# A two-layer audio tower on one core: the gate in two halves with the first loop's drain woven into the second, and the turn of u3 and one projection moved

## The chip, the core and the metric

The kernel runs as one program on 1 core of a Trainium2 chip. Its engines work side by side, each through a queue of its own in order: TensorE (PE: matmuls; PEld: the loading of their weights), VectorE (DVE), ScalarE (ACT), GpSimd (POOL) and SyncE (SP, which issues most of the DMAs). They meet only at semaphores. The metric is device time in microseconds (us), as the median of the runs shown.

## The reference: what is computed

32 sequences of 250 steps x 64 channels go through a patch embedding and four residual blocks, each behind a layer norm. Cut to what matters:

```python
h = tok(x)                       # convolutions of 4, 8, 16 steps, averaged, + pos -> (32, 235, 128)
h = h + ssm(layernorm(h))        # diagonal state space: project, scan, project
# layer 0's expert: ONE expert of 16 for each sequence, chosen by its mean
u2 = layernorm(h)
scores = softmax(mean(u2, axis=1) @ Wg + bg); idx = argmax(scores); gate = scores[idx]
h = h + gate * (u2 @ We[idx] + be[idx])
h = h + gated_linear_attention(layernorm(h))   # q, k = relu; a = sigmoid; v; decay a over time
h = h + switch_ffn(layernorm(h))               # token-wise routing, capacity 1.2, 16 experts
```

The gate needs the mean over all 235 steps of a sequence, but of that sequence only.

## The kernel before

All is float32. The 32 sequences are 16 units (`U = 16`) of two (`BU = 2`), so that a unit has 470 tokens. Three stages follow one another.

**First loop** (`units(eng, body, 3)`, L230). Every engine runs its `body(u)` for u = 0 to 18: unit u is convolved (L492 to L505), unit u-1 normalised, projected and scanned (L519 to L548 on PE, `state` L1067 and L1070 on DVE), unit u-2 gets the scan's projection back (`y1`, L523 on PE into bank `psY`, added into `h` by DVE at L1039), its second norm (L530, L542; ACT L775 to L789) and `u2` (L1055). DVE sums `u2` over time for unit u-3 (`msum`, L1044). The last three passes, 16 to 18, only empty this pipeline: no new unit starts. The product that closes a pass on DVE is `dterm` (L1073).

**Gate**, between the loops (PE L563 to L574, DVE L1083 to L1108, one Exp on ACT at L804). PE waits for `msum` of all 16 units, multiplies by `wg`, DVE takes softmax and argmax for 32 rows at once with each step waiting for the one before, PE turns the results, and DVE writes `pick` (the experts' numbers), `gate` and `gbias`. The same piece folds the switch weights into `wvx` and `bvx`. SP then loads the picked experts (`wsel`, L314), and POOL scales them and adds `gbias` into `h` (`scale_weights`, L396 and L398).

**Second loop** (`units(eng, body, 4)`). In pass u, unit u gets its layer-0 expert (`expert_ffn`, eight matmuls in four places, L588 and L589, with the result turned to token rows), ACT copies it to `h` (L839, L840), DVE takes its statistics (L1177), ACT normalises it into `u3t` (L856), PE turns that back to feature rows (L677, bank 6) and ACT copies it to `u3` (L871). Unit w = u-1 is projected: `projection(2, ...)` is a (L628, then Sigmoid on ACT at L823, which needs a table set of its own: L821 and L825 load the sets), then q, k and v. Unit v_ = u-2 grows its attention matrix by levels of 2, 4, ... 64 and across the two tiles: PE `level` and near products (L598, L607), DVE scales `qs` and `k` and merges (L1156, L1162, L1173), the product across tiles is L707, and ACT places the pieces into `attn` (near L866, far L875, cross L880). Unit y = u-3 multiplies `attn` by v (AV, L642 to L645) and DVE divides, adds and routes (`den` L1216, `pay` L1230). Unit z = u-4 is written out (`plain` on ACT, L831; POOL scatters the routed rows into `slots`). PE's order within a pass is written out by hand; before, it is: a of w, AV of y, level 2, the expert of u, level 4, q, level 8, k, level 16, v, level 32, **the turn of u3**, level 64, ranks, near products of w, cross product of v_.

**Experts of layer 1** at the end: rows gathered by expert, two matmuls, and 64 indirect DMAs of POOL that write the result.

A wait is written `need(engine, semaphore, value)`. What comes behind it on the same engine waits too.

Of the kernel before, what the change touches and what calls it, by code (L numbers as in the profile page):

```python
# [22 lines left out]
ALU = mybir.AluOpType  # L23
# [7 lines left out]
P = 128  # L31
B = 32
# [27 lines left out]
HEAD = U * NT * P - NTOK  # L60
ROW = P + 3
# [23 lines left out]
def bass_audio_tower_kernel(nc, ins, slots, out):  # L85
    ctx = ExitStack()
    with ctx:
# [12 lines left out]
        def const(name):  # L100
# [42 lines left out]
        gate = sb("gate", [P, B])  # L143
# [62 lines left out]
        near_ps, far_ps = pair[1], pair[2]  # L206
        rank_ps = near_ps[:, 0, 256:256 + NT * E]
# [8 lines left out]
            gate_pe gate_dve gate_act pick_ready wsel0 wsel1  # L216
# [13 lines left out]
        def units(eng, body, depth):  # L230

            for u in range(U + depth):
                body(u, u % 2)
# [37 lines left out]
        def _(sp):  # L273
# [51 lines left out]
            sp.wait_ge(s["pick_ready"], 1)  # L325
# [32 lines left out]
        def _(pool):  # L358
# [31 lines left out]
            def scale_weights(n):  # L390

                pool.wait_ge(s[f"wsel{n % 2}"], 32 * (n // 2 + 1))
                for b in range(BU):
                    own = seg(h, n)[:, b * L:(b + 1) * L]
                    at = n * BU + b
                    pool.tensor_scalar(own, own, gbias[:, at:at + 1], None, ALU.add)  # L396
                    own = wsel[n % 2][:, b, :]
                    sc = pool.tensor_scalar(own, own, gate[:, at:at + 1], None, ALU.mult)  # L398
# [49 lines left out]
            pool.wait_ge(s["gate_dve"], 4)  # L448
            scale_weights(0)
            units(pool, body, 4)  # L450
# [30 lines left out]
        def _(pe):  # L481
# [28 lines left out]
            def body(u, par):  # L510
# [40 lines left out]

            pe.wait_ge(s["cst_in"], 16)
            pe.wait_ge(s["ssm_in_dma"], 32)
            units(pe, body, 3)


            gps = bk[0]
            pe.wait_ge(s["wb_in"], WB_IN)
            pe.wait_ge(s["msum_ready"], U)
            pe.wait_ge(s["h0"], U)  # L560
            pe.wait_ge(s["vin_ready"], U)
            pe.wait_ge(s["h1"], U)
            pe.matmul(gps[0:B, 0:E], msum[:, :], wg[:, :], start=True, stop=True).then_inc(s["gate_pe"], 1)  # L563
            pe.matmul(bk[5][:, 0:E], const("center"), wswitch[:, :], start=True, stop=True).then_inc(s["fold_pe"], 1)
            pe.wait_ge(s["gate_dve"], 2)
            pe.matmul(bk[1][0:E, 0:B], gs[:, 3 * E:4 * E], const("ident")[0:B, 0:B], start=True, stop=True)
            pe.matmul(bk[2][0:1, 0:B], pick_f[:, :], const("ident")[0:B, 0:B], start=True, stop=True)\
              .then_inc(s["gate_pe"], 1)
            pe.wait_ge(s["gate_dve"], 3)
            pe.matmul(bk[3][:, 0:B], const("ones")[0:E, :], gT[:, :], start=True, stop=True)  # L570
            pe.matmul(bk[4][:, 0:B], be0[:, :], gT[:, :], start=True, stop=True).then_inc(s["gate_pe"], 1)
            need(pe, "fold_dve", 1)
            pe.matmul(bk[6][:, 0:E], wv[:, :], wswitch_c[:, :], start=True, stop=True)
            pe.matmul(bk[6][:, E:2 * E], cols[:, 9:10].to_broadcast([P, P]), wswitch_c[:, :], start=True, stop=True)\  # L574
              .then_inc(s["fold_pe"], 1)
            pe.wait_ge(s["gate_dve"], 4)
            pe.wait_ge(s["fold_dve"], 3)
            pe.wait_ge(s["pads_ready"], PADS)
            pe.wait_ge(s["route_bf"], 2)
# [31 lines left out]
            def body(u, par):  # L611

                w, v_, y = u - 1, u - 2, u - 3
                wp, vp, yp = 1 - par, par, 1 - par
# [826 lines left out]
```

## Time and profile before

| | us |
|---|---|
| median of 3 runs (608.0 to 611.27) | 608.53 |
| the profiled execution | 610.25 |
| its span in the trace | 608.5 |

| engine | busy us | share of the span |
|---|---|---|
| PE | 436.3 | 72% |
| DVE | 402.2 | 66% |
| ACT | 274.3 | 45% |
| POOL | 252.5 | 42% |

The span runs from the first to the last instruction of the profiled execution; what its own time has beyond it lies around the program. No engine is busy throughout: the share of each changes from stage to stage, and what a wait costs is to be read within a stage. The first loop's last unit enters its drain at 178 us, the second loop's first projection starts at 219.7 us, its last routed rows leave at 495 us, and the scatters of the last stage fill the rest up to 608 us. The rows further down are times from the span's start.

### The profile page before, as it was taken

The page shows a single profiled execution, that of the slowest core. Times are in us where ns is not written, and L with a number is a line of the kernel's source. Part 1 is how long each engine was busy: PE and PEld are TensorE (multiplying, and loading weights), DVE is VectorE, ACT ScalarE, POOL GpSimd, SP SyncE. Part 2 cuts the span into 40 slices and gives each one's busy share as a digit, 9 for nine tenths or more (in the row PEclk, how much of TensorE's full clock was granted, in tenths as well). Part 3 has the DMA queues.
Part 4 walks back from the last instruction along what each step waited for, and adds up shares of the span by engine and source line. Part 5 has one row for each costly group of instructions (what it writes and reads, how often), then busy time and mean ns, then how long its engine had stood idle before and what let it go on. Part 6 is the DMA issues. An engine that isn't in the chain of part 4 may idle for free.

```text
span 608.5 us, 14308 instructions
## 1 busy us (share of the span) xinstructions
PE 436.3 (72%) x5216; PEld 314.3 (52%) x5216; DVE 402.2 (66%) x1557; ACT 274.3 (45%) x616; POOL 252.5 (42%) x369
## 2 busy tenths in 40 slices
PE   2799999999985467888888888888875448464300
PEld 1566656566641445666666666666654417364200
DVE  6956666667563216898889999999988517554410
ACT  0223333342423057777778888888873323101000
POOL 4001010101000312266655666666544334777773
PEclk9989999999997559999889999999999568765655
DMA  5042121212100000011111111111101018111000
GB/s 170 17 166 76 50 82 46 85 44 88 43 0 2 18 17 12 11 44 37 33 37 32 37 37 37 36 37 36 29 24 28 21 55 284 35 42 33 15 19 1
DMA packets 26726, 29.14 MB, mean 48 GB/s; under 512 B 5287, under 2 KB 21269, under 8 KB 26400
## 3 DMA queue, kind: packets, MB, share of 16 engines
q1 hardware_dynamic: 21872, 23.37, 12.3%
q0 software_dynamic: 4352, 4.47, 3.0%
q8 instruction: 42, 0.69, 0.4%
q10 hardware_dynamic: 432, 0.38, 0.2%
q14 instruction: 28, 0.23, 0.1%
HBM read 15.06 MB, written 17.69 MB: 54 GB/s over the span
## 4 chain that ended last, share of the span: by engine, by line
PE 34%; DVE 31%; POOL 13%; issue 10%; ACT 8%; DMA 2%; SPq 0%; DVEq 0%; POOLq 0%; ACTq 0%
POOL out L456 10%; ACT u3t L856 4%; PE pair L498 4%; DVE k L1162 4%; DVE ln_stats L1177 3%; DVE qs L1156 3%; PE pair L628 3%; DVE pay L1230 3%; PE pair L530 3%; PE pair L523 3%; PE pair L598 3%; DVE state L1067 3%; PE pair L542 2%; PE pair L707 2%; PE pair L607 2%
## 5 line engine op out<-in xcount | busy, mean ns | idle before, releaser
L441 POOL DMA_INDIRECT slots<-pay,slot x64 | 73.3, 1145 | 23.4 <-issue 14.0
L386 POOL TENSOR_TENSOR qs<-xin 128x248 f32<-128x248 f32 x16 | 13.1, 818 | 133.3 <-DMA xin<-in_x 133.3
L456 POOL DMA_INDIRECT out<-res,u x56 | 55.0, 982 | 28.7 <-issue 16.8
L598 PEld LDWEIGHTS pair<-qs,k 128*32 128x32 f32 x2560 | 30.9, 114 | 51.6 <-DVE near L1173 49.2
L598 PE MATMUL pair<-qs,k 128*32 128x32 f32 x2560 | 40.3, 201 | 21.6 <-DVE near L1173 21.3
L628 PE MATMUL pair<-u,wqka 128*128 128x470 f32 x96 | 52.7, 634 | 0.8 <-ACT u L871 0.7
L396 POOL TENSOR_SCALAR h<-h,gbias 128x235 f32<-128x235 f32 x32 | 28.8, 901 | 50.0 <-DMA wsel<-in_we 50.0
L1156 DVE TENSOR_TENSOR qs<-qs,prod 128x256 f32<-128x256 f32 x96 | 37.8, 394 | 17.3 <-PE pair L607 13.3
L737 PE MATMUL pair<-wexp_c,ut 128*128 128x128 f32 x128 | 25.0, 358 | 26.6 <-DVE res L1346 26.6
L1346 DVE SCALAR_TENSOR_TENSOR res<-pair,u 128x128 f32<-128x128 f32 x56 | 15.8, 344 | 40.1 <-DMA out<-res,u 24.0
L409 POOL TENSOR_TENSOR h2c<-v,std 128x64 f32<-128x64 f32 x16 | 4.7, 291 | 90.7 <-DVE v L1325 79.0
L492 PE MATMUL pair<-xin,plain 128*128 128x236 f32 x128 | 30.3, 382 | 12.1 <-DVE plain L980 12.1
L1162 DVE TENSOR_TENSOR k<-k,prod 128x256 f32<-128x256 f32 x96 | 37.9, 395 | 0.0
L737 PEld LDWEIGHTS pair<-wexp_c,ut 128*128 128x128 f32 x128 | 21.9, 259 | 30.2 <-issue 25.7
L771 ACT ACTIVATE sq<-pair 128x470 f32<-128x470 f32 x16 | 9.0, 562 | 59.2 <-PE pair L519 59.2
L505 PE MATMUL pair<-qs,wconv 128*128 128x234 f32 x128 | 33.0, 363 | 0.0
L492 PEld LDWEIGHTS pair<-xin,plain 128*128 128x128 f32 x128 | 25.6, 201 | 13.8 <-DVE plain L980 12.1
L498 PEld LDWEIGHTS pair<-qs,wconv 128*128 128x128 f32 x128 | 25.1, 196 | 13.2 <-issue 12.3
L588 PE MATMUL pair<-wsel,u 128*107 128x128 f32 (+1 forms) x128 | 28.1, 304 | 4.9 <-POOL wsel L398 4.9
L498 PE MATMUL pair<-qs,wconv 128*128 128x236 f32 x128 | 31.5, 370 | 0.0
L505 PEld LDWEIGHTS pair<-qs,wconv 128*128 128x128 f32 x128 | 24.5, 191 | 13.1 <-issue 12.4
L856 ACT ACTIVATE u3t<-h,ln_shift,ln_rstd 128x128 f32<-128x128 f32 x64 | 26.3, 482 | 9.7 <-DVE ln_shift L1281 9.7
(247 smaller groups left out, 1212.4 us busy)
## 6 DMA issues: line engine op xcount, KB each, us to landing
slots<-empty SPq DMA_DIRECT2D x12, 393.0 KB, 3.5
xin<-in_x SPq DMA_DIRECT2D x15, 248.0 KB, 2.8
u<-slots SPq DMA_DIRECT2D x14, 262.0 KB, 3.9
wsel<-in_we SPq DMA_DIRECT2D x32, 64.0 KB
out<-plain SPq DMA_DIRECT2D x16, 128.0 KB
out<-plain SPq DMA_DIRECT2D x16, 107.0 KB
wexp<-in_wexp SPq DMA_DIRECT2D x1, 1024.0 KB, 4.8
bexp<-in_bexp SPq DMA_DIRECT2D x1, 1024.0 KB, 6.8
```

The lines of the kernel that those rows point to most:

```text
L396: pool.tensor_scalar(own, own, gbias[:, at:at + 1], None, ALU.add)
L441: pool.indirect_dma_start(out=slots, out_offset=bass.IndirectOffsetOnAxis(ap=slot[zp][:, m:m + 1], axis=0), in_=pay[zp][:, m, :], in_offse ...
L456: pool.indirect_dma_start(out=out, out_offset=bass.IndirectOffsetOnAxis(ap=rows[e][:, m, P + 2:P + 3].bitcast(I32), axis=0), in_=res[e % R ...
L492: mm = pe.matmul(psD[:, 0:BU * LE].rearrange("p (b t) -> p b t", b=BU), wdiff[:, j, :], xin[par][:, :, 1, 2 * j:2 * j + LE], start=(j == 0 ...
L498: mm = pe.matmul(psA[:, 0:BU * LE].rearrange("p (b t) -> p b t", b=BU), wconv[:, 2 * j, :], sums[par][:, 0, :, 2 * j:2 * j + LE], start=(j ...
L505: mm = pe.matmul(psO[:, 0:BU * LO].rearrange("p (b t) -> p b t", b=BU), wconv[:, 2 * j + 1, :], sums[par][:, 1, :, 2 * j:2 * j + LO], star ...
L598: mm = pe.matmul(near_at(n, b)[32 * g:32 * g + 32, m * 32:m * 32 + 32], kk[:, at:at + 32], qq[:, at:at + 32], start=True, stop=True)
L628: pe.matmul(two(bk[bank][:, 0:W]), wqka[:, i, :], u3[wp][:, :, 0:L], start=True, stop=True)\
L737: mm = pe.matmul(bk[6 + e % 2][:, m * P:(m + 1) * P], ut[e % 2][:, m, :], wexp_c[:, e, :], start=True, stop=True)
L856: nm = act.activation(u3t[:, m, :], by_token(u)[:, m, :], ACT.Identity, scale=ln[0]["rstd"][:, m:m + 1], bias=ln[0]["shift"][:, m:m + 1])
L1156: tt(qr, qr, tl.to_broadcast(shape), ALU.mult)
L1162: last = tt(kl, kl, tr.to_broadcast(shape), ALU.mult)
```

## The change

The gate is computed in two halves of 16 sequences (`HB`), cut into pieces 0 to 4 that stand in different passes: half 0 in passes 10 to 14 of the first loop (`GATE_1 = 10`), half 1 in passes 3 to 7 of the second (`GATE_2 = 3`). Its PSUM results go to `psY` (half 0) and to a free part of `near_ps` (half 1). The bodies of both loops become `first` and `second`, and `stages` runs the three drain passes of the first in turn with the first three of the second: first(16), second(0), first(17), second(1), first(18), second(2). In `second`, PE's projection a of unit w moves behind AV, and the turn of u3 with ACT's copy of it moves to the end of the pass, behind the cross product. `gate` the tile is now called `gate_sc`.

```diff
-        def units(eng, body, depth):
-            for u in range(U + depth):
-                body(u, u % 2)
+        def stages(first, second):
+            for u in range(U):
+                first(u, u % 2)
+            for u in range(3):
+                first(U + u, u % 2)
+                second(u, u % 2)
+            for u in range(3, U + 4):
+                second(u, u % 2)
...
             def load_expert(k, par):
                 u = 2 * k + par
+                need(sp, "pick_ready", 1 if u < U // 2 else 2)
                 need(sp, "h2T", u - 1)
...
             def scale_weights(n):
+                need(pool, "gate_read", 3 if n < U // 2 else 6)
+                need(pool, "u2_ready", n + 1)
                 pool.wait_ge(s[f"wsel{n % 2}"], 32 * (n // 2 + 1))
...
+            def gate(half, piece):
+                own = slice(half * HB, half * HB + HB)
+                g = gate_ps[half]
+                if piece == 0:
+                    need(pe, "wb_in", WB_IN)
+                    need(pe, "msum_ready", (half + 1) * U // 2)
+                    if half == 0:
+                        pe.matmul(g[:, E:2 * E], const("center"), wswitch[:, :], start=True, stop=True)
+                    pe.matmul(g[0:HB, 0:E], msum[:, own], wg[:, :], start=True, stop=True).then_inc(s["gate_pe"], 1)
+                if piece == 2:
+                    need(pe, "gate_dve", 2 * half + 2)
...
+                if piece == 3:
+                    need(pe, "gate_read", 3 * half + 2)
...
                 if live(y):
                     need(pe, "state_ready", y + 1)
                     need(pe, "h1", y)
+                    need(pe, "gate_read", sum(GATE_1 + piece < u for piece in (0, 2, 3)))
                     pe.matmul(psY[:, 0:W], ssm_out[:, :], state[:, :], start=True, stop=True).then_inc(s["y1"], 1)
...
+                gate(0, u - GATE_1)
...
-                if live(w):
-                    need(pe, "u3_ready", w + 1)
-                    need(pe, "v_ready", w)
-                    projection(2, 0, "a_mm")
                 if live(y):
                     need(pe, "near_placed", y * 4 + 4)
                     need(pe, "far_placed", y * 3 + 3)
                     need(pe, "cross_placed", y + 1)
...
                     mm.then_inc(s["av"], 1)
+                if live(w):
+                    need(pe, "u3_ready", w + 1)
+                    need(pe, "v_ready", w)
+                    projection(2, 0, "a_mm")
                 level(1, 2)
...
                 level(5, 32)
-                if live(u):
-                    need(pe, "u3_normed", u + 1)
-                    need(pe, "u3_ready", u)
-                    for m in range(NT):
-                        mm = pe.transpose(bk[6][:, m * P:(m + 1) * P], u3t[:, m, :], const("ident"))
-                    mm.then_inc(s["u3T"], 1)
                 level(6, 64)
...
+                gate(1, u - GATE_2)
                 if live(w):
                     need(pe, "qs_ready", w + 1)
...
                     mm.then_inc(s["lv128"], 1)
+                if live(u):
+                    need(pe, "u3_normed", u + 1)
+                    need(pe, "u3_ready", u)
+                    for m in range(NT):
+                        mm = pe.transpose(bk[6][:, m * P:(m + 1) * P], u3t[:, m, :], const("ident"))
+                    mm.then_inc(s["u3T"], 1)
...
+            def gate_read(half, piece):
+                own = slice(half * HB, half * HB + HB)
+                ps = gate_ps[half]
+                if piece == 1:
+                    need(dve, "wb_in", WB_IN)
+                    need(dve, "gate_pe", 3 * half + 1)
+                    if half == 0:
+                        dve.tensor_copy(wswitch_c[:, :], ps[:, E:2 * E]).then_inc(s["fold_dve"], 1)
+                    stt(g(0), ps[0:HB, 0:E], 1.0 / L, gate_b[0:HB, :], ALU.mult, ALU.add)\
+                        .then_inc(s["gate_read"], 1)
+                if piece == 3:
+                    need(dve, "gate_pe", 3 * half + 2)
+                    if half == 0:
...
+                    dve.tensor_copy(pick[:, own], ps[0:1, E:2 * E]).then_inc(s["pick_ready"], 1)
+                    dve.tensor_copy(gT[:, own], ps[0:E, 0:E]).then_inc(s["gate_read"], 1)
+                if piece == 4:
...
             def first(u, par):
                 v, y, z = u - 1, u - 2, u - 3
+                gate_read(0, u - GATE_1)
                 if live(y):
                     need(dve, "y1", y + 1)
...
+                gate_read(1, u - GATE_2)
                 products(0, 1)
...
+                gate(1, 1 if u == GATE_2 + 1 else 0)
                 products(1, 2)
...
+                gate(1, 2 if u == GATE_2 + 1 else 0)
                 if live(w):
                     need(dve, "q_ready", w + 1)
                     need(dve, "a_ready", w + 1)
```

DVE's own `gate(half, piece)` (not shown in full) holds the chain of softmax and argmax: piece 1 is six operations, piece 2 five, each waiting for the one before, now on 16 rows.

What this moves in the queues is seen at three places. First PE at the handover between the loops. Before, behind the last pass but two of the first loop (L548 is its last matmul): passes 17 and 18, the gate, and then the first expert.

```order
L548 MATMUL pair<-u,ssm_in 128x470
L523 MATMUL pair<-state,ssm_out 128x470
L530 MATMUL pair<-h,cst 128x470
L542 MATMUL pair<-sq,cst 128x470
L563 MATMUL pair<-wg,msum 32x16
L564 MATMUL pair<-wswitch,cst 128x16
L566 MATMUL pair<-cst,gs 16x32
L567 MATMUL pair<-cst,pick_f 1x32
L570 MATMUL pair<-gT,cst 128x32
L571 MATMUL pair<-gT,be 128x32
L573 MATMUL pair<-wswitch_c,wv 128x16
L574 MATMUL pair<-wswitch_c,cols 128x16
```

In the changed kernel, from the same L548 (now L587) on, the last rows of the first unit's expert (L599, L600), the turn of its u3 (L732), and only then pass 17 (L562, L569, L581) and the projection a of the first unit (L651):

```order
L599 MATMUL pair<-wsel,u 128x128
L600 MATMUL pair<-cst,h 128x128
L599 MATMUL pair<-wsel,u 107x128
L600 MATMUL pair<-cst,h 107x128
L732 MATMUL pair<-cst,u3t 128x128 x4
L562 MATMUL pair<-state,ssm_out 128x470
L569 MATMUL pair<-h,cst 128x470
L581 MATMUL pair<-sq,cst 128x470
L651 MATMUL pair<-u,wqka 128x470
L599 MATMUL pair<-wsel,u 128x128
```

The gate is gone from here, the first unit's expert and the turn stand ahead of pass 17's three matmuls, and the projection a follows these directly.

Second, PE in a pass of the second loop. Before, the turn (L677) stands between level 32 and level 64 (both L607):

```order
L607 MATMUL pair<-qs,k 32x32 x8
L677 MATMUL pair<-cst,u3t 128x128 x4
L607 MATMUL pair<-qs,k 64x64 x4
L686 MATMUL pair<-onehot,upper_bf 128x64
L688 MATMUL pair<-onehot,ones_bf 128x48
```

and the pass ends with the cross product (L707), on which the next pass follows with a (L628) and AV (L642 to L645):

```order
L707 MATMUL pair<-qs,k 128x128 x2
L628 MATMUL pair<-u,wqka 128x470
L642 MATMUL pair<-v,attn 128x145
L643 MATMUL pair<-v,attn 128x145
L645 MATMUL pair<-v,attn 128x145
L642 MATMUL pair<-v,attn 128x145
L643 MATMUL pair<-v,attn 128x145
```

In the changed kernel (L725 is the cross product, L732 the turn, L661 to L664 AV, L651 a):

```order
L725 MATMUL pair<-qs,k 128x128 x2
L732 MATMUL pair<-cst,u3t 128x128 x4
L661 MATMUL pair<-v,attn 128x145
L662 MATMUL pair<-v,attn 128x145
L664 MATMUL pair<-v,attn 128x145
L661 MATMUL pair<-v,attn 128x145
L662 MATMUL pair<-v,attn 128x145
L664 MATMUL pair<-v,attn 128x145
L651 MATMUL pair<-u,wqka 128x470
```

The turn has moved behind the cross product, and a behind AV.

Third, ACT in the same pass. Before (L856 is u3t, L871 the copy to u3, L875 the far pieces and L880 the cross piece of `attn`, L821 and L825 the table loads around Sigmoid):

```order
L856 ACTIVATE u3t<-h,ln_shift,ln_rstd 128x128 x4
L861 ACTIVATE r_exps<-r_shifted 128x64
L866 COPY attn<-near 32x2x2x32 x4
L871 COPY u<-pair 128x512
L875 COPY attn<-pair 32x2x2x32 x2
L875 COPY attn<-pair 64x2x2x64
L880 COPY attn<-pair 128x2x128
L821 ACT_TABLE_LOAD
L823 ACTIVATE a<-pair,cols 128x2x235
L825 ACT_TABLE_LOAD
L831 ACTIVATE plain<-pay,r_lift,r_gain 128x128 x4
```

and in the changed kernel (the copy to u3 is L907):

```order
L881 ACTIVATE u3t<-h,ln_shift,ln_rstd 128x128 x4
L886 ACTIVATE r_exps<-r_shifted 128x64
L891 COPY attn<-near 32x2x2x32 x4
L897 COPY attn<-pair 32x2x2x32 x2
L897 COPY attn<-pair 64x2x2x64
L902 COPY attn<-pair 128x2x128
L907 COPY u<-pair 128x512
L843 ACT_TABLE_LOAD
L845 ACTIVATE a<-pair,cols 128x2x235
L847 ACT_TABLE_LOAD
L853 ACTIVATE plain<-pay,r_lift,r_gain 128x128 x4
```

The copy to u3 now stands behind the cross piece, so the far pieces come one copy earlier.

## Rows read from the trace of the kernel before

**Rows 1.** Windows of core 0: length, busy us (count) per engine, granted clock, DMA, GB/s.

```profile
178.00:219.70 41.70, 19.04 (x54) 10.07 (x54) 14.78 (x44) 9.14 (x21) 8.72 (x12) 0.66 0.04 10
...
274.00:289.00 15.00, 12.80 (x268) 9.57 (x266) 12.97 (x65) 10.90 (x26) 10.01 (x15) 0.91 0.14 37
351.70:367.00 15.30, 12.70 (x277) 9.46 (x278) 13.85 (x69) 12.36 (x30) 10.19 (x15) 1.00 0.15 36
```

**Rows 2.** Timeline, pass 13 of loop one: start, length, engine, line, shape, count [idle<-releaser].

```profile
148.99 1.06 PE L523 MATMUL pair<-state,ssm_out 128*128 128x470 f32 x2 [0.29 <-DVE state L1070]
...
148.85 0.70 DVE L1073 SCALAR_TENSOR_TENSOR h<-u,cols,h 128x470 f32<-128x470 f32 x1
...
153.46 0.40 DVE L931 SCALAR_TENSOR_TENSOR h<-pair,ffn 128x236 f32<-128x236 f32 x1 [1.56 <-PE pair L498]
```

**Rows 3.** Timeline of the handover between the loops.

```profile
185.45 1.05 PE L548 MATMUL pair<-u,ssm_in 128*128 128x470 f32 x2 [0.19 <-DVE u L1052]
...
189.58 0.70 DVE L1073 SCALAR_TENSOR_TENSOR h<-u,cols,h 128x470 f32<-128x470 f32 x1
...
191.51 1.93 PE L530 MATMUL pair<-h,cst 128*128 128x470 f32 x2 [0.74 <-DVE h L1039]
...
196.07 0.65 ACT L786 ACTIVATE std<-pair,eps 128x470 f32<-128x470 f32 x1 [2.02 <-PE pair L542]
...
214.04 0.87 DVE L1177 BATCH_NORM_STATS2 ln_stats<-h 128x6 f32<-128x128 f32 x4 [9.09 <-ACT h L840]
...
217.92 1.12 PE L677 MATMUL pair<-cst,u3t 128*128 128x128 f32 x4 [4.77 <-ACT u3t L856]
...
219.71 1.93 PE L628 MATMUL pair<-u,wqka 128*128 128x470 f32 x2 [0.67 <-ACT u L871]
```

**Rows 4.** Timeline, DVE's gate operations at the handover.

```profile
199.38 0.16 DVE L1084 TENSOR_REDUCE gs<-gs 32x1 f32<-32x16 f32 x1
...
201.52 0.16 DVE L1097 TENSOR_REDUCE pick_f<-gs 32x1 f32<-32x16 f32 x1
...
204.79 0.17 DVE L1108 COPY bvx<-pair 128x16 f32<-128x16 f32 x1
```

**Rows 5.** Timeline, one unit of the second loop.

```profile
353.38 0.66 PE L677 MATMUL pair<-cst,u3t 128*128 128x128 f32 x4 [1.33 <-ACT u3t L856]
...
354.64 0.59 ACT L871 COPY u<-pair 128x512 f32<-128x512 f32 x1
...
355.12 0.92 ACT L875 COPY attn<-pair 32x128 f32<-32x128 f32 x3
...
356.34 0.37 ACT L880 COPY attn<-pair 128x256 f32<-128x256 f32 x1 [0.30 <-PE pair L707]
...
356.99 0.47 PE L642 MATMUL pair<-v,attn 128*128 128x145 f32 x2
...
358.03 0.65 ACT L823 ACTIVATE a<-pair,cols 128x470 f32<-128x470 f32 x1
...
358.70 1.28 ACT L825 ACT_TABLE_LOAD   x1
...
358.73 0.16 DVE L1216 TENSOR_SCALAR den<-pair 128x4 f32<-128x4 f32 x1 [0.61 <-PE pair L645]
...
360.00 1.65 ACT L831 ACTIVATE plain<-pay,r_lift,r_gain 128x128 f32<-128x128 f32 x4
...
361.80 0.36 ACT L840 COPY h<-pair 107x256 f32<-107x256 f32 x1
...
363.45 0.45 DVE L1177 BATCH_NORM_STATS2 ln_stats<-h 128x6 f32<-128x128 f32 x2
```

**Rows 6.** Chain of waits, second loop: start, length, what; first, second and last unit.

```profile
247.87 1.12 DVE pay L1230 x4
...
263.21 1.12 DVE pay L1230 x4
...
451.48 1.12 DVE pay L1230 x4
```

More of the change, by code:

```diff
@@ L397, in scale_weights @@
                     own = wsel[n % 2][:, b, :]
-                    sc = pool.tensor_scalar(own, own, gate[:, at:at + 1], None, ALU.mult)
+                    sc = pool.tensor_scalar(own, own, gate_sc[:, at:at + 1], None, ALU.mult)
                 sc.then_inc(s["wsel_scaled"], 1)
@@ L447, in _ @@
             last_slot = pool.to_reg(E * CAP - 1)
-            pool.wait_ge(s["gate_dve"], 4)
             scale_weights(0)
-            units(pool, body, 4)
+            for u in range(U + 4):
+                body(u, u % 2)
             def scatter(e):
@@ L709, in body @@
                     mm.then_inc(s["lv128"], 1)
-            units(pe, body, 4)
+                if live(u):
[4 more added lines that the diff above has]
+                    mm.then_inc(s["u3T"], 1)
+            stages(first, second)
             pe.wait_ge(s["a_ready"], U)
@@ L765, in _, with gate, first @@
         def _(act):
-            def body(u, par):
+            def gate(half, piece):
+                if piece == 1:
+                    need(act, "gate_dve", 2 * half + 1)
+                    act.activation(gs[0:HB, 2 * E:3 * E], gs[0:HB, E:2 * E], ACT.Exp).then_inc(s["gate_act"], 1)
+            def first(u, par):
                 v, y = u - 1, u - 2
@@ L833, in body @@
                     pl.then_inc(s["plain_ready"], 1)
+                gate(1, u - GATE_2)
+                if u == 0:
+                    need(act, "pads_ready", PADS)
                 if live(u):
@@ L881, in body @@
                        .then_inc(s["cross_placed"], 1)
-            units(act, body, 4)
+                if live(u):
+                    need(act, "u3T", u + 1)
+                    act.copy(u3[par][:, :, :].rearrange("p b t -> p (b t)"), bk[6]).then_inc(s["u3_ready"], 1)
+            stages(first, second)
             for c in range(4):
@@ new lines, in gate @@
+            def gate(half, piece):
+                if piece == 1:
+                    need(dve, "gate_read", 3 * half + 1)
+                    then(dve.tensor_reduce(g1(0), g(0), AX_X, ALU.max))
+                    ts(g(1), g(0), g1(0), None, ALU.subtract).then_inc(s["gate_dve"], 1)
+                    then(ts(g(4), g(0), g1(0), None, ALU.is_equal))
+                    then(tt(g(4), g(4), const("first_wins")[0:HB, 0:E], ALU.mult))
+                    then(dve.tensor_reduce(g1(1), g(4), AX_X, ALU.max))
+                    then(ts(g(4), g(4), g1(1), None, ALU.is_equal))
+                if piece == 2:
+                    need(dve, "gate_act", half + 1)
+                    then(dve.tensor_reduce(g1(2), g(2), AX_X, ALU.add))
+                    then(dve.reciprocal(g1(3), g1(2)))
+                    then(ts(g(3), g(4), g1(3), None, ALU.mult))
+                    then(tt(g(5), g(4), const("expert_id")[0:HB, :], ALU.mult))
+                    dve.tensor_reduce(pick_f[0:HB, :], g(5), AX_X, ALU.add).then_inc(s["gate_dve"], 1)
@@ L1035, in body, with first @@
+            def first(u, par):
                 v, y, z = u - 1, u - 2, u - 3
+                gate_read(0, u - GATE_1)
                 if live(y):
@@ L1045, in body @@
                        .then_inc(s["msum_ready"], 1)
+                gate(0, u - GATE_1)
                 if live(u) and u > 0:
@@ L1335, in body @@
                     ts(r0["gain"][:, :], pay[yp][:, :, P], 1.0, None, ALU.add).then_inc(s["prob_ready"], 1)
-            units(dve, body, 4)
+            stages(first, second)
             def finish(e):
```

123 lines of the change are left out of this document (48 added, 75 removed).

## The prediction

> **What bounds it now.** I read the slices of the page first, for where no engine is full, then the timeline there, then the chain of waits through both loops. Three things matter. In the first loop a pass hangs on one ring that goes through y1: PE has 0.29 us of wait left in front of it, and DVE waits 1.56 us for the convolution later in the same pass [rows 2]. In the handover, 41.7 us long, PE, DVE and ACT are all half idle, and the granted clock is 0.66 of full [rows 1]: the drain of the first loop runs alone, then the gate alone, then the first unit's expert, norm and turn alone [rows 3]. In the second loop a pass takes 263.21 - 247.87 = 15.34 us [rows 6], with DVE busy for 13.85 and ACT for 12.36 of some 15.3 [rows 1]. What links the two is seen in [rows 5]: PE waits 1.33 us for u3t before it turns it, level 64 and the cross product come after that, ACT's cross copy after those, a (L628) after that, then AV, and DVE waits 0.61 us for AV. The 100 us of scatters at the end are not touched.
>
> **The change, part by part.** All sums are made within the profiled execution (610.25 us; its span is 608.5); the median of the runs shown, 608.53, is 1.7 lower, and I take the same saving from it.
>
> **1. Gate half 0 in the first loop: +2.6.** Its DVE operations stand where DVE waits: pieces 1 and 2 together took 201.68 - 199.38 = 2.3 [rows 4] and lie in two passes, each in front of a wait of 1.56 [rows 2], so they cost nothing (without that wait, 2.3). PE's small matmuls at the ends of passes 10, 12 and 13 stand ahead of a y1 that waits anyway. What costs is y1 itself: in passes 11, 13 and 14 it now also waits until DVE has read the previous result out of its bank, and those reads stand on DVE behind dterm. y1 began at 148.99 while dterm ran to 149.55 [rows 2]; with two, five and two small reads behind it, about 0.09 apart and 0.17 long [rows 4] (the spacing is an estimate, half of that length), y1 begins some 0.8, 1.0 and 0.8 late. The ring has no slack, so this stays: +2.6. Ends: 1.5 (half of each wait hidden) and 4.
>
> SP's loads of the experts and POOL's scaling move with it: they are then done during the last passes, POOL's behind its last sum for the convolution, so that the first expert finds its weights. Later loads still come one at a time when a buffer is free, as before. If the loads were late they would cost at most what they do now.
>
> **2. The handover: -16.5.** From bu of pass 16 (L548, ends 186.5) [rows 3] I go on in the new order. The first expert follows at once (eight matmuls of 128 columns; by the 1.06 and 1.93 for 470 columns some 2.3 us at the full clock and 4.2 at the low one, an estimate), ACT copies it (0.6), and DVE, in its own order behind dterm of pass 16 (ends 190.3), takes the statistics: from there to the end of the turn it took 214.04 to 219.04, 5.0 [rows 3], so 195.3. y1 of pass 17 stands behind the turn on PE, a new wait: it was at 189.7. With the low clock I take 1.93 for a matmul of this size, as L530 has it at 191.51 [rows 3]: y1 ends at 197.2, DVE's add and the wait for it take 0.7, and from L530's start to the end of the Ln at L786 it was 191.51 to 196.72, 5.2 [rows 3]: 203.2. There the projection a of the first unit may start (it waits for this Ln), where it started at 219.71 [rows 3]. Saved: 16.5. If the clock were high for the three matmuls (1.06 each [rows 2] for 1.93), 2.6 more: 19.1; if the first expert ran at the low clock, the statistics begin 1.0 later: 15.5. From a on, pass 1 has the old order in all that matters; msum of the last unit stands before pass 2 on DVE, 0.6 us in a pass in which DVE is mostly idle.
>
> **3. Turn and a in the second loop: -0.58 a pass.** Without the turn before it, level 64 needs only the scaled k, so lv64 no longer holds ACT. ACT becomes the path to AV: its near copies end at 354.64, and the far copies can start there instead of 355.12, since the copy to u3 (0.59) is gone from before them; 0.92 and the cross copy's 0.37 bring 355.93 [rows 5]. The cross product, no longer behind 1.33 of PE's wait and 0.66 of turn, is done by then. AV can start at 355.97 where it started at 356.99: 1.02 saved, and DVE's den (358.73) follows it. The turn itself and the copy to u3 lie in the shadow of far copies and AV. Given back: a now starts when AV is done (357.7), takes 1.06 [rows 2], Sigmoid 0.65, the second table load 1.28, plain 1.65 less an overlap of 0.1, and the copies of the expert's result 0.51: 362.8, where DVE's statistics (363.45, moved to 362.43) wait for it [rows 5]. That is 0.44 of new wait, behind which all of DVE's pass is queued. So 1.02 - 0.44 = 0.58. Ends: 0 (another ACT step late as well) and 1.02 (the statistics don't wait). First to last in [rows 6] are 13 passes: 13 x 0.58 = 7.5 (0 to 13.3). The pass from a of unit 0 to the first AV has the same gain without the wait: 1.0.
>
> A rule of the Trainium skill speaks against this. By the page "ScalarE: Activation LUTs", section "What ACT_TABLE_LOAD costs", each switch of the set costs a drain of about 1.38 us besides the load's 1.28. Here the load is 1.28 as the page has it, but it begins 0.02 after the Sigmoid's end and nothing lies behind it, so by this trace the drain isn't paid.
>
> **4. Gate half 1 in the second loop: +1.6.** Its two chains, 2.3 together [rows 4], stand on DVE in pass 4, in its full order: one ahead of the statistics, where the 0.44 of wait takes up a part, one ahead of qs, where what is left of the wait for AV (0.61 [rows 5]) takes up about 0.3. The reads in passes 4, 6 and 7 (five, 0.17 each) fall in that same wait. Ends: 1.2 (both waits taken in full) and 3.2 (nothing hidden).
>
> **Sum**: +2.6 - 16.5 - 7.5 - 1.0 + 1.6 = -20.8. 610.25 becomes 589.4, and the median 587.7: I say 588.
>
> **Rivals.**
> *The second loop gains nothing.* ACT has 12.36 of work in a pass [rows 1], and with a behind AV its ring runs from AV through a, Sigmoid, load, plain, copies, q, k, u3t and the copies into attn back to AV. If that ring, or POOL behind it, holds the pass at 15.34, the 7.5 are lost: 595. For it: the lateness of 0.44 is real by these rows. Against: ACT still has 3 us free per pass.
>
> *The clock falls inside the passes.* The 13 passes took 451.48 - 247.87 = 203.6 [rows 6], 4.2 more than 13 x 15.34, and where they were longer the granted clock was 0.91 and not 1.00 [rows 1]: PE ran for a while at 1.2 instead of 2.4 GHz. PE's gaps now lie elsewhere. If it falls for that long in each pass (1.4 each; three had it), the loop pays 14 more: 602, less what of it ACT's path hides, 598. The Trainium skill's "TensorE: Matmul & The Clock Gate", section "HAM oscillation", tells of such a clock that falls and rises in every round of a loop because of PE's waits; in this trace it did in three of 13.
>
> *Slower: PE at the low clock for whole passes of the second loop.* PE is busy for 12.7 of 15.3 at the full clock [rows 1], and a matmul at the low clock takes 1.93 for 1.06. A pass all at 1.2 GHz then needs some 22 us and PE bounds it: +7 a pass. Three such passes eat the gain; with four or more it is slower, 617 with four. For it: PE's first passes follow a handover at the low clock. Against: once full, a pass leaves PE few gaps, and the one shown has 1.00.
>
> *The table rule holds after all* once Sigmoid waits for PE: 1.38 more on the ring per pass, 13 x 1.38 = 18 against 7.5 + 1.0 gained: 606, by the page's drain. This sentence's figure alone is the page's.
>
> *Better than said*: full clock in the handover (-2.6), no lower clock later (-4.2): 581.
>
> **Chances.** The forecast (582 to 593) 0.62; nothing in the second loop 0.13; clock within passes 0.12; better 0.05; slower by whole passes 0.05; table drain 0.03. The range 579 to 600 leaves out the last two and a part of the clock's case. A measurement tells 0.5%, 3 us, from no change: faster 0.93, the same 0.03, slower 0.04.
>
> **What would show it.** Right: y1 in passes 11, 13 and 14 starting up to 1 us after its state is ready; a of the first unit near 206; no wait of PE for u3t between levels 32 and 64, passes of 14.7 to 14.8 us, DVE waiting for ACT's copy of the expert's result. Wrong: passes at 15.3 or more, a granted clock well under 1.00 between 220 and 430, or a handover in which PE's expert or ACT waits for POOL's scaled weights.

## The result, and the profile after

The changed kernel takes 588.36 us (median of 4 runs, 586.53 to 589.72), the kernel before 608.26 beside it: a ratio of 0.9668, interval 0.9618 to 0.9719. The forecast was 588.0. The profiled execution took 589.72, its span is 587.9, 20.6 less than before, where the sum of the forecast has 20.8.

The windows of the changed kernel, with the columns of [rows 1]: the handover from 178 us to the first unit's a, one pass of the second loop, and two places of low clock in it:

```profile
178.00:206.85 28.85, 17.10 (x49) 7.59 (x48) 12.67 (x27) 9.93 (x22) 2.92 (x4) 0.81 0.02 5
341.21:356.12 14.91, 12.66 (x279) 9.46 (x282) 14.35 (x70) 12.18 (x30) 9.37 (x16) 1.00 0.14 38
254.00:258.00 4.00, 4.00 (x66) 2.51 (x53) 3.36 (x19) 1.63 (x6) 1.68 (x2) 0.58 0.30 69
367.00:372.00 5.00, 5.00 (x53) 4.11 (x42) 3.45 (x15) 3.18 (x7) 3.63 (x6) 0.70 0.03 9
```

From 178 us to the first unit's a it was 41.7 us in [rows 1] and is 28.85 now, and DVE has 14.35 us of work in a pass of 14.91, where it had 13.85 in 15.3.

y1 of passes 11 to 14 in the timeline of PE (in [rows 2] this wait was 0.29, for `state` alone):

```profile
129.70 1.03 PE L562 MATMUL pair<-state,ssm_out 128*128 128x470 f32 x2 [0.68 <-DVE gs L1071]
139.93 1.06 PE L562 MATMUL pair<-state,ssm_out 128*128 128x470 f32 x2 [0.29 <-DVE state L1143]
151.82 1.03 PE L562 MATMUL pair<-state,ssm_out 128*128 128x470 f32 x2 [1.17 <-DVE gT L1082]
162.92 1.03 PE L562 MATMUL pair<-state,ssm_out 128*128 128x470 f32 x2 [0.42 <-DVE gbias L1086]
```

Three of the four now end their wait with a read of the gate. With y1 of pass 10 at 118.58 and that of pass 16 at 183.41, six passes took 64.83; at the 10.26 of an undisturbed pass they take 61.56. So half 0 costs 3.3.

The handover, in the timeline; it answers to [rows 3]:

```profile
189.10 1.06 PE L587 MATMUL pair<-u,ssm_in 128*128 128x470 f32 x2 [0.19 <-DVE u L1125]
...
190.00 0.39 PE L599 MATMUL pair<-wsel,u 128*128 128x128 f32 x2
...
195.83 0.36 DVE L1322 SCALAR_TENSOR_TENSOR ln_shift<-ln_agg,ln_rstd 128x4 f32<-128x4 f32 x1 [0.70 <-ACT ln_rstd L837]
196.23 1.65 ACT L881 ACTIVATE u3t<-h,ln_shift,ln_rstd 128x128 f32<-128x128 f32 x4 [0.43 <-DVE ln_shift L1322]
...
197.93 1.12 PE L732 MATMUL pair<-cst,u3t 128*128 128x128 f32 x4 [6.01 <-ACT u3t L881]
...
198.84 1.77 PE L562 MATMUL pair<-state,ssm_out 128*128 128x470 f32 x2
...
201.35 1.93 PE L569 MATMUL pair<-h,cst 128*128 128x470 f32 x2 [0.73 <-DVE h L1111]
...
206.85 1.91 PE L651 MATMUL pair<-u,wqka 128*128 128x470 f32 x2 [0.98 <-issue]
```

The expert's matmuls follow bu at once and need no weights that aren't there. Then PE stands 6.01 us in front of the turn, and the last unit's y1, which is behind it in PE's order, begins only after it. From bu (L587, L548 before, the last matmul of pass 16) to a (L651) it is 17.75 us, 34.26 in [rows 3].

One unit of the second loop, in the timeline; it answers to [rows 5]:

```profile
340.29 0.95 PE L651 MATMUL pair<-u,wqka 128*128 128x470 f32 x2
340.49 0.16 DVE L1256 TENSOR_SCALAR den<-pair 128x4 f32<-128x4 f32 x1 [0.40 <-PE pair L664]
...
341.28 0.65 ACT L845 ACTIVATE a<-pair,cols 128x470 f32<-128x470 f32 x1 [0.91 <-PE pair L651]
341.95 1.28 ACT L847 ACT_TABLE_LOAD   x1
343.25 1.65 ACT L853 ACTIVATE plain<-pay,r_lift,r_gain 128x128 f32<-128x128 f32 x4
...
345.05 0.36 ACT L865 COPY h<-pair 107x256 f32<-107x256 f32 x1
345.45 0.49 DVE L1216 BATCH_NORM_STATS2 ln_stats<-h 128x6 f32<-128x128 f32 x2
...
349.03 0.15 DVE L1322 SCALAR_TENSOR_TENSOR ln_shift<-ln_agg,ln_rstd 128x4 f32<-128x4 f32 x1
...
349.22 1.65 ACT L881 ACTIVATE u3t<-h,ln_shift,ln_rstd 128x128 f32<-128x128 f32 x4 [0.85 <-DVE ln_shift L1322]
...
355.39 0.16 DVE L1256 TENSOR_SCALAR den<-pair 128x4 f32<-128x4 f32 x1 [0.38 <-PE pair L664]
```

The wait of 1.33 for u3t is gone from PE. A pass is best cut at three points of DVE: den, the first statistics of `h`, and shift. Here that is 4.96 (340.49 to 345.45), 3.58 and, through u3t, the copies into `attn` and AV back to den, 6.36: 14.90. The kernel before had 4.72 (358.73 to 363.45 in [rows 5]), 3.39 and 7.23, by these two rows of its timeline:

```profile
366.84 0.15 DVE L1281 SCALAR_TENSOR_TENSOR ln_shift<-ln_agg,ln_rstd 128x4 f32<-128x4 f32 x1
...
374.07 0.16 DVE L1216 TENSOR_SCALAR den<-pair 128x4 f32<-128x4 f32 x1 [0.61 <-PE pair L645]
```

So the last stretch gave 0.87 and the first two took back 0.43. Behind the gate's passes and at the full clock, the changed kernel has the first and the last stretch alike in every pass; the middle one lies between 3.43 and 3.77.

### The profile page after: what moved, and what is told of

Its sections match the earlier page's. It is cut to its first block, busy times and chain, and to the rows that moved or that the text cites. A ratio compares the mean times of both kernels' runs of the same rounds, so it can differ in the third digit from the quotient of the medians.

```text
span 587.9 us, 14379 instructions
## 1 busy us (share of the span) xinstructions
PE 430.5 (73%) x5226; PEld 311.0 (53%) x5226; DVE 407.4 (69%) x1573; ACT 271.9 (46%) x617; POOL 247.2 (42%) x369
## 4 chain that ended last, share of the span: by engine, by line
PE 32%; DVE 27%; ACT 13%; POOL 13%; issue 12%; DMA 2%; DVEq 0%; POOLq 0%; SPq 0%
POOL out L467 11%; PE pair L509 4%; DVE k L1201 3%; PE pair L609 3%; PE pair L562 3%; PE pair L569 3%; ACT u3t L881 3%; DVE qs L1195 3%; DVE state L1140 3%; PE pair L581 2%; PE pair L651 2%; PE pair L661 2%; DVE ln_stats L1216 2%; PE pair L573 2%; DVE pay L1271 2%
## 5 line engine op out<-in xcount | busy, mean ns | idle before, releaser
L452 POOL DMA_INDIRECT slots<-pay,slot x64 | 67.2, 1050 | 22.3 <-issue 14.6
L651 PE MATMUL pair<-u,wqka 128*128 128x470 f32 x96 | 51.1, 617 | 1.9 <-issue 1.0
L407 POOL TENSOR_SCALAR h<-h,gbias 128x235 f32<-128x235 f32 x32 | 31.0, 970 | 34.9 <-DMA wsel<-in_we 34.9
L1195 DVE TENSOR_TENSOR qs<-qs,prod 128x256 f32<-128x256 f32 x96 | 37.9, 395 | 7.5 <-PE pair L609 5.1
L618 PE MATMUL pair<-qs,k 128*32 128x32 f32 (+1 forms) x384 | 18.6, 211 | 21.2 <-DVE k L1201 15.6
```

The costliest lines, as they stand in the source:

```text
L452: pool.indirect_dma_start(out=slots, out_offset=bass.IndirectOffsetOnAxis(ap=slot[zp][:, m:m + 1], axis=0), in_=pay[zp][:, m, :], in_offse ...
L651: pe.matmul(two(bk[bank][:, 0:W]), wqka[:, i, :], u3[wp][:, :, 0:L], start=True, stop=True)\
L1195: tt(qr, qr, tl.to_broadcast(shape), ALU.mult)
```

## The experiments

The interval between two passes' first `pay` (L1271) is called a pass below; behind the gate's passes the changed kernel has 14.73 to 14.94, but for one of 15.17 at the full clock and one of 15.95 in which the clock fell. "From y1 to a" is from y1 of pass 10 to the first unit's a: 88.27 in the changed kernel (118.58 to 206.85). Single times of one kernel lie up to 7 us from their median, so what a small edit does is read from these stretches, and the median only bears it out. In the diffs `turn` stands for the wait for `u3t` and the four transposes; ACT's copy to `u3` moves with it.

**Which part gave what.** The change with the turn and a put back:

```diff
                 level(4, 32)
+                turn(u)
                 level(5, 64)
...
-                turn(u)
...
+                if live(w): projection(2, 0, "a_mm")
                 if live(y): ...AV...
-                if live(w): projection(2, 0, "a_mm")
```

> The changed kernel with the turn of u3 and the projection a put back where they were: the gate in halves and the woven drain alone. If the terms add: the first projection a of the second loop some 13 us earlier than before (219.7 to about 207), passes of the second loop at 15.3 as before, 2 to 3 us for gate half 1 in passes 4 to 7, so about 597 us. Rival 1, the shorter passes come from the halved gate or from a clock that stays up, not from the moved turn: passes of 14.8 here too, about 589. Rival 2, the handover gains only together with the moved turn: a at 212 or later, above 602.

Measured: 597.07 us, ratio 0.9827 [0.9762, 0.9892]. The first a is at 206.98, as in the changed kernel, and the passes behind the gate's are 15.33 to 15.35 (the last 15.44), as before. The opposite, the kernel before with only the turn and a moved (the diff above, reversed):

> The kernel before with the turn of u3 behind the cross product and a behind AV, nothing else. If the terms add: no wait of PE for u3t between levels 32 and 64, passes of 14.8 where they were 15.34, the first AV 1.0 to 1.3 earlier, a handover of the old length: 599 to 601 us, 3 less if the clock stays up. Rival, the moved pair gains nothing by itself: passes of 15.3, 608.

Measured: 597.81, ratio 0.981 [0.9755, 0.9864]; a at 219.83 as before, passes of 14.51 to 14.98. The two parts work in different stretches and add up: against the 607.52 of the kernel before beside them they give 10.4 and 9.7, 20.1 together, and the whole change 19.9 (the intervals reach some 3 to 4 us to either side). In this kernel, which has no gate in its second loop, the first four passes took 14.51, 14.94, 14.80 and 14.88, together 59.13; in the changed kernel 62.73. So these passes are 3.6 longer with half 1 in them; how much of it is the gate is worked out in the next section.

**The place of a.** The changed kernel with a ahead of AV:

```diff
+                if live(w): projection(2, 0, "a_mm")
                 if live(y): ...AV...
-                if live(w): projection(2, 0, "a_mm")
```

> The changed kernel with the projection a back ahead of AV; the turn stays behind the cross product. My reading: a now waits for the copy to u3, which stands behind ACT's cross copy (0.6), and AV waits for a (0.9), so AV starts about 1.2 later, of which the earlier Sigmoid gives 0.4 back: passes of 15.5, about 598 us, slower than the change by 10. Rival, a's place costs as much as the turn's place gains, so a ahead of AV is the better order: passes of 14.4, about 583.

Measured: 601.82, ratio 0.9891 [0.9854, 0.9927]; the passes at the full clock behind the gate's are 15.67, so that more was lost than the 15.5 of the reading. Rows of its timeline:

```profile
409.51 0.59 ACT L907 COPY u<-pair 128x512 f32<-128x512 f32 x1
410.15 1.05 PE L651 MATMUL pair<-u,wqka 128*128 128x470 f32 x2 [0.68 <-ACT u L907]
...
412.72 0.16 DVE L1256 TENSOR_SCALAR den<-pair 128x4 f32<-128x4 f32 x1 [1.79 <-PE pair L668]
```

PE waits for the copy to u3, AV stands behind a, and DVE waits 1.79 for AV where it waits 0.40 in the changed kernel. The turn alone would have been a loss of 0.33 a pass; the two moves belong together.

**ACT's copies.** The forecast let DVE's statistics wait 0.44 a pass for ACT's copies of the expert's result. Here these come ahead of plain:

```diff
+                if live(u): act.copy(ht[:, :, 0, :], hp[:, :, 0, :]); ...
                 if live(z): ...plain...
-                if live(u): act.copy(ht[:, :, 0, :], hp[:, :, 0, :]); ...
```

> The changed kernel with ACT's two copies of the expert's result ahead of plain instead of behind it. By the prediction DVE waits 0.44 us a pass for these copies: passes of 14.35 instead of 14.8, about 582.5 us. Rival, from the trace of the change: DVE is busy for 14.4 of 15.0 us and waits for the copies for 0.2 at most, the rest of what was given back lies elsewhere: passes of 14.6 to 14.8, 586 to 588.5.

Measured: 586.46, ratio 0.9626 [0.9577, 0.9674], passes of 14.50 to 14.90. From den to the statistics it is 4.76 (354.13 to 358.89) where the changed kernel has 4.96: the wait for the copies is 0.2, not 0.44.

**Two costs that can be moved.** First the gate's half 0: DVE's reads go into its wait for the second norm, and PE's pieces behind var2 (L581), the two later ones from the end of passes 12 and 13 into passes 13 and 14:

```diff
-                gate(0, u - GATE_1)                      # PE, end of the pass
+                gate(0, {0: 0, 3: 2, 4: 3}.get(u - GATE_1, -1))    # PE, behind var2
...
-                gate_read(0, u - GATE_1)                 # DVE, behind dterm
+                gate_read(0, {0: 1, 3: 3, 4: 4}.get(u - GATE_1, -1))    # DVE, ahead of u2
```

> The gate's half 0 with PE's later pieces one place earlier in their pass (behind var2) and DVE's reads in DVE's wait for the second norm, no longer behind dterm. Theory (the first loop lost 3.3 us because y1 of passes 11, 13 and 14 waited for those reads): y1 starts at the old spacing of some 10.2 us in all of passes 10 to 14, the first unit's a comes 3.3 earlier than in the changed kernel, near 203.5, and the time is 585. Rival (the loss is the small matmuls' and DVE's own work in a ring without slack, wherever they stand): a near 206.5 and 588, no change.

Measured: 584.79, ratio 0.961 [0.9558, 0.9662]. y1 of passes 10 to 16 takes 62.64 (118.65 to 181.29) for 64.83, and from y1 to a it is 85.97: 2.2 to 2.3 of the 3.3 are gone. Passes 13 and 14 still take 10.71 each for 10.26. By the rows of its timeline PE's small matmuls (155.06 to 155.77 in pass 13) now stand ahead of bu there, and DVE waits 0.35 and 0.36 for bu (157.58 and 168.29), which it doesn't in the passes without them. So the rival, that the gate's own work costs wherever it stands, holds for this part.

Then the turn at the head of the next pass, so that in the drain it comes after the last unit's y1, C2 (L569) and var2:

```diff
             def second(u, par):
+                if live(w): turn(w)
                 if live(y): ...AV...
...
-                if live(u): turn(u)
```

> The turn of u3 and ACT's copy of it at the head of the next pass, ahead of AV, and no longer at the end of their own. In the steady second loop the order is the same. In the drain y1, C2 and var2 of the last unit now go ahead of PE's 6 us of wait for u3t. Theory (in the changed handover y1 of the last unit stands idle behind the turn, the new wait that the forecast named): a of the first unit near 203.4 where the changed kernel had 206.85, time 585. Rival (y1's add stands behind the statistics and the shift on DVE, and the turn's 1.3 us comes ahead of a anyway): a no more than 1 us earlier, 587.5 to 588.5.

Measured: 583.87, ratio 0.9586 [0.9533, 0.9639]. Its handover in the timeline of PE:

```profile
193.30 1.05 PE L562 MATMUL pair<-state,ssm_out 128*128 128x470 f32 x2 [1.45 <-DVE state L1143]
196.54 1.93 PE L569 MATMUL pair<-h,cst 128*128 128x470 f32 x2 [2.19 <-DVE h L1111]
...
203.72 1.94 PE L651 MATMUL pair<-u,wqka 128*128 128x470 f32 x2 [0.68 <-ACT u L844]
```

y1 is 5.5 earlier, but C2 behind it waits 2.19 for DVE's add, which stands behind shift, so that a comes 3.1 earlier (y1 to a 85.21). That is the theory's 3.4 with a part of the rival in it. Both edits together:

> The two edits of the runs before together. Theory: the savings lie in different stretches (passes 11 to 14 and the handover) and add: a of the first unit near 200, time 581.7. Rival: the sum of what the two show singly under their rivals, 587 to 588.

Measured: 581.12, ratio 0.9542 [0.9487, 0.9597], but from y1 to a it is 85.48 in its profiled execution, no better than either alone: the clock fell early in it (last section). And with ACT's copies ahead of plain as well:

> The same two edits and ACT's copies of the expert's result ahead of plain, which alone gave 586.5. Theory (three different stretches): 2 us under the kernel with the two edits, 579.5 to 580. Rival (ACT's order in the handover decides, and the copies ahead of plain give nothing with the turn in the next pass): the time of the kernel with the two edits.

Measured: 583.49, ratio 0.9589 [0.9534, 0.9644]. Its profiled execution, of 578.61 us, has 83.00 from y1 to a: 5.3 less than the changed kernel, close to the sum of 2.3 and 3.1. So the two savings add up where the clock doesn't fall early. Whether the third edit is worth keeping isn't shown: the medians of the two kernels stand in the other order, and their intervals overlap.

**What holds a pass now.** DVE's products of level 2 into its wait ahead of den:

```diff
                 merge(0, 1)
+                products(1, 2)
                 need(dve, "av", y + 1)
                 ts(den, ...)
-                products(1, 2)
```

> DVE's products of level 2 (0.37 us) from behind den into DVE's wait of 0.40 for AV ahead of it. Two theories of what holds a pass of the changed kernel at 14.75 to 14.9 us. Ring through ACT's copies (AV, a, Sigmoid, load, plain, copies of the expert's result, statistics): DVE comes to its statistics 0.3 earlier and waits there for the copies, passes and time stay, 588. Ring through DVE (den to shift in DVE's order, then u3t, copies into attn, AV): 0.3 less in each of some 13 passes, 584.

Measured: 586.54, ratio 0.9635 [0.9603, 0.9668]; passes of 14.74 to 14.94, no shorter. Rows of its timeline:

```profile
339.67 0.16 DVE L1257 TENSOR_SCALAR den<-pair 128x4 f32<-128x4 f32 x1 [0.31 <-PE pair L664]
...
344.23 0.36 ACT L865 COPY h<-pair 107x256 f32<-107x256 f32 x1
344.62 0.49 DVE L1216 BATCH_NORM_STATS2 ln_stats<-h 128x6 f32<-128x128 f32 x2
```

From den to the statistics it is 4.95, as in the changed kernel, though DVE has less to do there; the statistics begin 0.03 after the copies' end. So it is the copies that hold the first stretch. With both edits:

> The same step of DVE's products with ACT's copies of the expert's result ahead of plain, so that the statistics no longer can wait for them. If both rings were about equally long, only this kernel gains what the two singly don't: passes of 14.3 to 14.5, 582.5 where the copies alone gave 586.5. If another thing holds the pass: 586.5.

Measured: 585.41, ratio 0.9638 [0.96, 0.9675]. Eight passes in a row take 116.39 (308.90 to 425.29), 14.55 each. In these rows DVE's chain holds it, with 4.75 from den to the statistics and 3.38 from there to shift:

```profile
337.49 0.16 DVE L1257 TENSOR_SCALAR den<-pair 128x4 f32<-128x4 f32 x1 [0.27 <-PE pair L664]
...
340.89 0.38 ACT L856 COPY h<-pair 107x256 f32<-107x256 f32 x1
...
342.24 0.45 DVE L1216 BATCH_NORM_STATS2 ln_stats<-h 128x6 f32<-128x128 f32 x2
...
345.62 0.15 DVE L1322 SCALAR_TENSOR_TENSOR ln_shift<-ln_agg,ln_rstd 128x4 f32<-128x4 f32 x1
```

That is above the 14.3 to 14.5 that was expected; in the median it can't be told from the copies alone. Last, shift three instructions earlier:

```diff
                 grow_k(4, 16)
+                if live(u): stt(ln[0]["shift"], ...)
                 step(tt(r["logit"], ...)); merge(4, 16); step(dve.tensor_reduce(r0["top"], ...))
-                if live(u): stt(ln[0]["shift"], ...)
```

> DVE's shift three instructions earlier (ahead of logit; it stands at 349.03, its input from ACT is there at 348.37, the new place is at 348.57). If the ring runs through shift, u3t and ACT's copies to AV, a pass loses 0.45 and is 14.3 to 14.45, or DVE's own work of 14.1 to 14.35 becomes the bound; 582.5. If DVE bounds the pass already by its work, whatever its order, the 0.45 turns up as a longer wait ahead of den: 588.

Measured: 589.9, ratio 0.969 [0.9655, 0.9724]; passes of 14.75 to 15.05. Its timeline:

```profile
349.05 1.65 ACT L881 ACTIVATE u3t<-h,ln_shift,ln_rstd 128x128 f32<-128x128 f32 x4 [0.25 <-DVE ln_shift L1315]
...
353.31 0.37 ACT L902 COPY attn<-pair 128x256 f32<-128x256 f32 x1 [0.37 <-PE pair L725]
```

ACT waits 0.25 for shift and no longer 0.85, but its cross copy now waits 0.37 for the cross product, which stands behind level 64 and so behind DVE's k. From shift to den it is now 6.83 to 6.85, where it was 6.35 to 6.36, so what shift gained is lost on the way to AV, and the passes stay. Five edits in one:

> All of it: reads in the wait, turn in the next pass, copies ahead of plain, products ahead of den, shift three earlier. By the sum of the rings a pass would be some 0.75 shorter than 14.66, but DVE has 13.9 to 14.35 us of work in it, so 14.1 to 14.35; the time 576 to 579. Rival (nothing beside the handover gains): that of the kernel with the first three, 578.6 to 583.5.

Measured: 582.66, ratio 0.9573 [0.9532, 0.9613], passes of 14.58 to 14.91, no shorter than without the last two edits (14.46 to 14.92): the rival. That the shift's new place takes back what the products gave would fit the two runs before; all but the shift together wasn't run.

## Why the forecast held, step by step

**1. Half 0: +2.6, measured +3.3.** The mechanism is right, y1 waits for the reads. With the reads it was late by 0.86, 1.63 and 0.84 where the sum had 0.8, 1.0 and 0.8. Too small was the term for the five reads of pass 13, and by one operation: the copy into `wvx` (L1078) that stands first among them took 0.68, the four behind it 0.15 to 0.16. POOL was at work beside it. In the run with DVE's products moved, where POOL began just behind this copy, the copy took 0.17 and y1 was late by 1.11 (rows in the last section). In the run with the reads moved the lateness of these three is gone, and 1.1 has come up in other places, 0.2 in pass 10 and 0.45 in passes 13 and 14 each.

**2. Handover: -16.5, measured 17.75 from bu to a, exactly the sum's 203.2 less 185.45.** Its order came as said: expert at once at the full clock, then the turn, then the last unit's three matmuls at 1.77 to 1.94 each. The wait that the forecast named, y1 behind the turn, was worth 3.1 by the run with the turn in the next pass.

**3. Turn and a: -0.58 a pass, measured -0.40 to -0.61 (15.34 to between 14.73 and 14.94; one pass of 15.17).** 1.02 saved was 0.87, from shift to den. What was given back was 0.43 in the pass shown. The sum has 0.44, though its own terms end at 362.75, 0.32 behind the 362.43 that it names. The cause given for it covers only 0.2 (ACT's copies ahead of plain, and DVE's products moved to no effect, show that from two sides). The rest lies between the statistics and shift, 3.43 to 3.77 where it was 3.38. In the pass shown it is 0.19, in front of one multiplication of DVE (L1195): this begins 0.44 behind the start of the aggregate before it (347.32 to 347.76), and 0.29 behind it in the pass of 3.43 (422.78 to 423.07). A scatter of POOL had begun at 347.51, and none ran in the other stretch. In the pass of 15.17 the profile puts 0.22 down to a wait for PE. What makes it was not tried by itself; POOL beside DVE is a candidate (below). Over the 13 passes these two moves gave 6.6 where the sum has 7.5: 61.36 less 59.13 in the first four by the kernel without the gate, and 138.06 less 133.7 in the nine behind them, a low clock of 1.1 taken off. The step from a to the first `pay` became 1.3 shorter (28.16 to 26.88), where -1.0 was in the sum.

**4. Half 1: +1.6, measured +2.7, and 0.9 of low clock on top.** The first four passes took 62.73, against 59.13 without the gate. But in the second of them the clock fell (0.58 at 254). Five variants that have such a fall in one of these passes took 62.45 to 63.05 (the two with a ahead of AV aside), and the four that have none, all with the reads moved or the turn in the next pass, 61.55 to 61.86. The run with only the first loop's reads moved has the second loop of the changed kernel; it took 61.86, and 15.29 for 16.16 in the second pass, with this window in the columns of [rows 1] (why the clock falls there in some kernels isn't shown):

```profile
250.00:265.00 15.00, 12.09 (x274) 9.45 (x274) 14.24 (x73) 11.39 (x27) 7.57 (x15) 1.00 0.14 35
```

So the gate costs 2.7 there, within the ends of 1.2 and 3.2. The mis-sized part is the cover: the forecast let the two chains of 2.3 stand in waits of 0.44 and 0.3. In the changed kernel the first chain takes 1.53 (247.68 to 249.21), and of the wait behind it only 0.2 is there. The second takes 0.94 (259.79 to 260.73), and the wait for AV behind it is 0.40, as it was a pass before, so that it covered nothing:

```profile
247.60 0.16 DVE L1256 TENSOR_SCALAR den<-pair 128x4 f32<-128x4 f32 x1 [0.40 <-PE pair L664]
247.68 0.15 DVE L1091 TENSOR_REDUCE gs<-gs 16x1 f32<-16x16 f32 x1
...
249.21 0.29 DVE L1187 TENSOR_TENSOR prod<-prod 128x128 f32<-128x128 f32 x1
...
265.30 0.16 DVE L1256 TENSOR_SCALAR den<-pair 128x4 f32<-128x4 f32 x1 [0.40 <-PE pair L664]
```

The two passes with the later reads are longer by 0.1 and 0.5 from shift to den (6.49 and 6.84 for 6.36).

**What cancelled.** Terms 1, 3 and 4 were 0.7, 0.9 and 1.1 too favourable, 2.7 together. Against it, the 13 passes of the kernel before held 4.2 us of low clock, which the sum left as it was; the changed kernel has 2.0 of it, 0.9 in the gate's second pass and 1.1 in the pass of 15.95 (0.70 granted from 367 to 372). Another 0.3 is the step from a to the first `pay`, and 0.4 lies behind the 13 passes (157.02 to 156.61); y1 of pass 10 comes 0.4 later (118.21 to 118.58). So it is in part luck that the time is right to 0.4, with errors of nearly 3 on either side; what the rows bear out in size is step 2, and step 3 in the main.

**The rivals.** That the second loop gains nothing falls by the two halves run apart. A clock that falls inside every pass, or for whole passes, isn't there: between the first `pay` and 445 us it fell in two places, by the windows. The table's drain falls with L847, which begins 0.02 after the Sigmoid's end (341.93), and plain 0.02 after the load's, though Sigmoid now waits 0.91 for PE. The Trainium skill's "ScalarE: Activation LUTs", section "What ACT_TABLE_LOAD costs", would have some 1.38 more in each pass there; this case's rows don't show it.

## What to carry to other kernels

Where the drain of one loop is woven into the fill of the next, the new waits decide: look on every in-order engine at what stands behind the first loop's last steps, and put the wait for the young chain behind them. A loop that has been tuned has several ways round of nearly equal length. Taking time from one of them shows nothing (the products, the shift) or half (the copies); cut the pass at points that all ways share and read which stretch got shorter before you judge an edit by its time. And before a longer stretch is charged to an edit, compare its granted clock with that of the same stretch in another run: 0.9 of the 3.6 here was the clock.

## What was not expected of the hardware

**DVE beside POOL.** The copy of step 1 and POOL's addition beside it, in the timeline of the changed kernel and then of the kernel with DVE's products moved:

```profile
150.48 0.85 POOL L395 TENSOR_TENSOR qs<-xin 128x248 f32<-128x248 f32 x1 [8.83 <-DMA xin<-in_x]
150.68 0.68 DVE L1078 COPY wvx<-wswitch_c 128x16 f32<-128x16 f32 x1
```

```profile
150.87 0.17 DVE L1078 COPY wvx<-wswitch_c 128x16 f32<-128x16 f32 x1
150.94 0.71 POOL L395 TENSOR_TENSOR qs<-xin 128x248 f32<-128x248 f32 x1 [9.10 <-DMA xin<-in_x]
```

In all seven kernels in which the addition began 0.09 to 0.20 ahead of the copy, the copy took 0.68 and ended within 0.04 of the addition's end. Where the addition began 0.07 behind it, it took 0.17, and 0.18 in the four kernels in which POOL did nothing beside it. A multiplication of DVE, 0.41 alone, was held for less:

```profile
338.82 0.90 POOL L407 TENSOR_SCALAR h<-h,gbias 128x235 f32<-128x235 f32 x1 [0.68 <-DMA wsel<-in_we]
...
338.95 0.60 DVE L1195 TENSOR_TENSOR qs<-qs,a 128x256 f32<-128x256 f32 x1
```

So it was in two passes of the changed kernel, with POOL 0.13 and 0.12 ahead; in four others POOL was 0.04 to 0.22 ahead, DVE kept its 0.41 to 0.42, and POOL took 1.14 to 1.32 for 0.90. The Trainium skill's "SBUF — State Buffer", section "SBUF: two separate sides", has the two engines share one pair of ports, whoever starts first keeping it for its whole instruction. The copy's rows agree. The multiplication's agree only that one of the two is slowed; DVE's ends at 339.55, before POOL's at 339.72, so the whole instruction isn't waited for there.

**The same order, another clock.** In the kernel with the two movable costs moved, PE was busy for all of 150 to 178, and the granted clock fell in the drain; in the kernel with only the reads moved, PE was as busy up to there, and it stayed. Windows of the first and then of the second:

```profile
178.00:184.00 6.00, 3.65 (x8) 1.05 (x7) 4.72 (x8) 0.56 (x1) 0.00 (x0) 0.79 0.00 0
184.00:190.00 6.00, 5.17 (x7) 1.92 (x8) 0.92 (x2) 1.81 (x3) 0.00 (x0) 0.50 0.01 3
```

```profile
178.00:184.00 6.00, 3.65 (x10) 1.29 (x9) 5.02 (x8) 0.56 (x1) 0.00 (x0) 1.00 0.00 0
184.00:190.00 6.00, 4.78 (x23) 2.67 (x21) 2.47 (x4) 3.06 (x5) 0.00 (x0) 1.00 0.00 0
```

PE had 3.65 us of work in the window from 178 in either, and one was granted the low clock of 1.2 GHz from some point in it. It costs 2.5 us from y1 to a (85.48 against 83.00 with all three edits, which has the same order in the first loop), of the size of the gain that an edit in the handover has. The 8 us between single times of that kernel (578.27 to 586.05) may be in part of this kind; how much was not measured.
